# Attention in groups of six heads, keys and values by half the heads, weights split in place

## The chip, the cores and the metric

The kernel runs on the 8 cores of one Trainium2 chip. Each core takes one of 8 batch entries with every weight; the cores do not talk to each other. The time is device microseconds of the slowest core, for one execution. Each core has TensorE (PE), VectorE (DVE), ScalarE (ACT), GpSimd (POOL) and SyncE (SP), which here only issues DMAs. The engines run their own instruction streams in order and meet through semaphores.

## The reference, cut to what matters

A tokenizer, a gated linear attention with a wide output projection, and a soft mixture of experts, on 512 image rows and 128 text rows of 192 features per core.

```python
# tokenizer: x is (8, 3, 512, 192), six frequency bands, W is (192, 6912)
xb = 2 * pi * x[..., None] * freq_bands
h = einsum('bnf,of->bno', concat([sin(xb), cos(xb)], -1).reshape(b, n, -1), W)
h = concat([h, txt], axis=1)                       # (8, 640, 192)
# attention on layernorm(h): 12 heads of 64, G = 4 groups of queries
k, v = x @ Wk, x @ Wv                              # (b, h, n, 64)
q = gelu((x @ Wq[g]) @ Wt[g] + bt[g])              # (g, b, h, n, 64)
q = ln(q) * gt[g] + betat[g]
phi = lambda z: concat([relu(z), relu(-z)], -1)    # 64 -> 128
kv = einsum('bhnd,bhnm->bhdm', phi(k), v)
out = einsum('gbhnd,bhdm->gbhnm', phi(q) / sqrt(128), kv)
out = out / (einsum('gbhnd,bhd->gbhn', phi(q) / sqrt(128), phi(k).sum(2)) + 1e-6)
out = out.transpose(1, 3, 0, 2, 4).reshape(b, n, 3072)
h = h + gelu(ln(out @ Wf + bf) * gf + betaf) @ Wo + bo
# experts: soft dispatch and combine over 32 slots, 8 experts of 24 hidden units
h = h + soft_experts(layernorm(h))
```

## The kernel before, in words

Most products are made in two or three bf16 passes: an operand is split into a high part (its bf16 value) and a low part (the rest), and high x high, high x low and low x high are added in PSUM.

**Tokenizer.** 18 pieces: for each half of the rows `u`, each pair of bands `i` and each cut `c` of the coordinates, 12 blocks of sine and cosine features meet their weights. `PIECES` is the order: for (u, i), all three cuts. ScalarE rounds the turns (`round_turns`, L160) and takes the sines (L166, L167), VectorE reduces (L187, L194) and makes the low parts (L208). Sync loads coordinates and weights in the order of its stream, with waits on `w_lo_ready` where a buffer of the ring of three is used again.

**Keys and values.** `KeysValues` takes 10 steps: for each tile of 128 rows (text first) both halves of the heads. A step projects keys and values of six heads (`project`), makes features, and adds to the sums of keys times values (`accumulate`) in the bank of the half. After the last step the sums go to SBUF (`store_high`, `store_low`). Its weights are loaded into a staging area, ScalarE copies the high part (`high_weights`, L511) and VectorE subtracts (`low_weights`, L542). Beside the steps run the folding of the query weights with `Wt` (`QueryWeights.fold`, L398), 12 duos of two head pairs.

**Attention.** `Attend` works on octets: 8 of the 48 (group, head) columns of a tile, 6 octets a tile, 30 in all, in software-pipelined slots. In slot k TensorE turns octet k (L786, four fp32 transposes), computes the queries of k+4 (L772 to L776, 5 matmuls of 512 columns), attends k-1 (L804 to L806, 24 small matmuls) and fuses k-3 with four chunks of `Wf` (`fuse`, L824, 24 matmuls of 384 columns into two banks that hold a whole tile). ScalarE does GELU (L887), squares (L894), features (L907; 4 instructions, or 8 where the octet holds two groups) and the high part of the outputs (L917). VectorE sums, centres, scales (L951 to L970), divides (L977 to L984) and makes the low part of the outputs (L992). The features are fp32 words; their high part is read in place, as every second half word (the stationary operand of L804 and L805, and an operand of L1081), and the low part is packed (L806). GpSimd computes the reciprocal root (L1072, L1074, a power over 8 columns) and the low features (L1081). Sync issues one transposing DMA an octet (`turn_outputs`, L752). When a tile is fused, its y is moved, normalized, turned, put through GELU and projected by `Wo` (`MOVE_Y` to `ADD`) beside the octets of the next tile.

The slots from -4 to 0 run beside steps 5 to 9 of keys and values (`FIRST`), the others after the last step.

**Output weights.** 24 chunks of `Wf` (384 KB each) and two parts of `Wo` come through a ring of four staging buffers. For each, ScalarE (even) or VectorE (odd, L640) copies the high part, and GpSimd (L651) or, for odd chunks from 11 on, VectorE (L643) subtracts for the low part; `stretches(s)` says how many in which step or slot, and Sync waits for a low part before it loads the buffer again.

## Time and profile before

| | |
|---|---|
| time of the kernel | 374.26 us, median of 3 runs (370.23 to 378.32) |
| the profiled execution | 370.11 us |
| its span on the slowest core | 368.4 us (the eight cores: 362.3 to 368.4) |
| granted clock of TensorE there, mean | 0.958 |
| busy: PE, PEld, DVE, ACT, POOL | 333.4, 239.3, 283.2, 271.2, 185.4 us |
| loads at the start | coordinates 384 KB a chunk, tokenizer weights 576 KB each |
| the chain that ended last | PE 46%, DVE 23%, issue 12%, ACT 9%, DMA 6%, POOL 3% |

The span runs from the first to the last instruction of the core. Busy time is the time in which at least one instruction of the engine was under way; a matmul's record covers its way through the array, so consecutive ones overlap. The granted clock is a share of the upper of TensorE's two levels, 2.4 GHz. L12 is line 12 of the kernel.

### The profile page before, as it was taken

The page shows a single profiled execution, that of the slowest core. Times are in us where ns is not written, and L with a number is a line of the kernel's source. Part 1 is how long each engine was busy: PE and PEld are TensorE (multiplying, and loading weights), DVE is VectorE, ACT ScalarE, POOL GpSimd, SP SyncE. Part 2 cuts the span into 40 slices and gives each one's busy share as a digit, 9 for nine tenths or more (in the row PEclk, how much of TensorE's full clock was granted, in tenths as well). Part 3 has the DMA queues.
Part 4 walks back from the last instruction along what each step waited for, and adds up shares of the span by engine and source line. Part 5 has one row for each costly group of instructions (what it writes and reads, how often), then busy time and mean ns, then how long its engine had stood idle before and what let it go on. Part 6 is the DMA issues. An engine that isn't in the chain of part 4 may idle for free.

```text
span 368.4 us, 7474 instructions; the slowest of 8 cores (362.3 to 368.4 us)
## 1 busy us (share of the span) xinstructions
PE 333.4 (91%) x2831; PEld 239.3 (65%) x2831; DVE 283.2 (77%) x507; ACT 271.2 (74%) x439; POOL 185.4 (50%) x180
## 2 busy tenths in 40 slices
PE   6899988998898775989799999999999998989986
PEld 6886776676676453656456666666766675655864
DVE  1689989979998969999996868777797668635432
ACT  2978789958856799798768997899789986821440
POOL 4000100014878559999976676775667567601000
PEclk9699999999999989899989999999999999999895
DMA  7999936001635004684322121311212233330001
GB/s 192 309 336 259 293 108 173 0 2 43 169 91 172 3 0 117 152 178 118 61 46 43 34 55 30 58 30 34 54 30 50 38 46 44 57 60 0 3 0 53
DMA packets 40836, 32.61 MB, mean 89 GB/s; under 512 B 33824, under 2 KB 35040, under 8 KB 40544
## 3 DMA queue, kind: packets, MB, share of 16 engines
q1 hardware_dynamic: 40800, 32.14, 35.3%
q8 instruction: 22, 0.36, 0.4%
q14 instruction: 14, 0.11, 0.1%
HBM read 23.77 MB, written 0.49 MB: 66 GB/s over the span
## 4 chain that ended last, share of the span: by engine, by line
PE 46%; DVE 23%; issue 12%; ACT 9%; DMA 6%; POOL 3%; SPq 1%; POOLq 0%; DVEq 0%; ACTq 0%
PE banks L824 25%; DVE large L208 3%; DMA large<-in_tok_w 3%; DMA sources<-sources 3%; PE banks L236 3%; PE banks L786 2%; DVE large L187 2%; ACT sources L907 2%; POOL large L651 2%; DVE large L640 2%; DVE sources L956 2%; DVE sources L951 1%; DVE sources L992 1%; DVE sources L970 1%; ACT large L172 1%
## 5 line engine op out<-in xcount | busy, mean ns | idle before, releaser
L824 PE MATMUL banks<-large,sources 128*128 128x384 bf16 x720 | 125.3, 332 | 6.9 <-DMA sources<-sources 3.4
L907 ACT ACTIVATE sources<-banks,fixed 64x512 f32<-64x512 f32 (+1 forms) x160 | 106.7, 667 | 17.9 <-PE banks L786 15.6
L824 PEld LDWEIGHTS banks<-large,sources 128*128 128x128 bf16 x720 | 69.8, 99 | 53.0 <-DMA sources<-sources 6.7
L1081 POOL TENSOR_TENSOR sources<-sources 128x512 bf16<-128x512 f32 x60 | 67.7, 1133 | 35.4 <-ACT sources L907 35.1
L236 PE MATMUL banks<-large 128*128 128x384 bf16 (+1 forms) x288 | 52.7, 340 | 6.8 <-ACT large L166 6.7
L1074 POOL TENSOR_TENSOR sources<-sources,fixed 128x8 f32<-128x8 f32 x30 | 53.5, 1783 | 2.3
L236 PEld LDWEIGHTS banks<-large 128*128 128x128 bf16 (+1 forms) x288 | 39.9, 154 | 17.5 <-issue 8.3
L651 POOL TENSOR_TENSOR large<-large 128x768 bf16<-128x768 f32 (+1 forms) x18 | 35.5, 1980 | 11.9 <-DVE large L640 7.6
L964 DVE TENSOR_REDUCE sources<-sources 128x8 f32<-128x512 f32 x30 | 20.5, 682 | 25.8 <-ACT sources L894 25.7
L302 POOL TENSOR_TENSOR fixed<-fixed 128x2 f32<-128x2 f32 (+1 forms) x3 | 1.3, 425 | 73.5 <-DVE fixed L317 73.5
L992 DVE TENSOR_TENSOR sources<-sources 128x512 bf16<-128x512 f32 x30 | 24.9, 828 | 8.8 <-ACT sources L917 8.8
L894 ACT ACTIVATE sources<-sources 128x512 f32<-128x512 f32 x30 | 18.9, 631 | 14.5 <-DVE sources L956 13.8
L804 PE MATMUL banks<-fixed,sources 128*128 128x65 bf16 x240 | 25.2, 193 | 4.3 <-DVE fixed L567 2.6
L804 PEld LDWEIGHTS banks<-fixed,sources 128*128 128x128 bf16 x240 | 22.2, 98 | 8.6 <-DVE fixed L567 3.1
L805 PE MATMUL banks<-fixed,sources 128*128 128x65 bf16 x240 | 25.2, 193 | 0.0
L806 PE MATMUL banks<-fixed,sources 128*128 128x65 bf16 x240 | 25.2, 193 | 0.0
L187 DVE SCALAR_TENSOR_TENSOR large<-large 128x768 f32<-128x768 f32 x18 | 18.2, 1013 | 7.3 <-ACT large L160 7.3
L805 PEld LDWEIGHTS banks<-fixed,sources 128*128 128x128 bf16 x240 | 22.1, 97 | 2.7
L806 PEld LDWEIGHTS banks<-fixed,sources 128*128 128x128 bf16 x240 | 22.1, 97 | 0.0
L917 ACT ACTIVATE sources<-sources 128x512 bf16<-128x512 f32 x30 | 18.7, 624 | 4.5 <-DVE sources L984 4.5
L166 ACT ACTIVATE large<-large 128x768 f32<-128x768 f32 x18 | 15.1, 837 | 9.0 <-DVE large L194 9.0
L984 DVE TENSOR_TENSOR sources<-banks,sources 128x512 f32<-128x512 f32 x30 | 20.7, 692 | 1.0
(178 smaller groups left out, 681.9 us busy)
## 6 DMA issues: line engine op xcount, KB each, us to landing
large<-in_wf SPq DMA_DIRECT2D x24, 384.0 KB, 3.6
large<-in_tok_w SPq DMA_DIRECT2D x9, 576.0 KB, 10.8
sources<-in_wq_t SPq DMA_DIRECT2D x1, 3072.0 KB, 16.6
large<-in_x SPq DMA_DIRECT2D x6, 384.0 KB, 11.1
sources<-in_kv_w SPq DMA_DIRECT2D x1, 1536.0 KB, 15.3
large<-in_wo SPq DMA_DIRECT2D x2, 288.0 KB, 3.3
sources<-sources SPq DMA_TRANSPOSE x30, 3.1
fixed<-in_bf SPq DMA_DIRECT2D x1, 384.0 KB, 12.8
```

The lines of the kernel that those rows point to most:

```text
L187: nc.vector.scalar_tensor_tensor(out=feat[:, 0:g].rearrange("p c n -> p (c n)"), in0=self.xt[:, u * self.CUTS + c].rearrange("p c n -> p ( ...
L236: last = self.nc.tensor.matmul(out, lhs, rhs, start=i == 0 and c == 0 and k == 0, stop=whole and ends and k == self.SLOTS - 1, skip_group_ ...
L651: self.nc.gpsimd.tensor_tensor(lo, ring, hi, ALU.subtract).then_inc(self.pool_lo, 1)
L804: mm(out, ph, self.kv.hi[:, hd, :], start=c == 0, stop=False, skip_group_check=True)
L805: mm(out, ph, self.kv.lo[:, hd, :], start=False, stop=False, skip_group_check=True)
L806: last = mm(out, pl, self.kv.hi[:, hd, :], start=False, stop=c == self.PAIRS - 1, skip_group_check=True)
L824: last = self.nc.tensor.matmul(self.ps_y[:, half, 0:self.HC], lhs, rhs[:, c, half * self.HC:(half + 1) * self.HC], start=c == 0 and n == 0 ...
L907: last = self.nc.scalar.activation(self.phi[sign * DH:(sign + 1) * DH, k % 2, lo:hi, head, :], self.ps_t[rows, k % 2, lo * P:hi * P].rearr ...
L984: self.nc.vector.tensor_tensor(self.o[:, k % 2].rearrange("p (a h d) -> p a h d", a=2, h=self.PAIRS), v[:, :, :, 0:DH], self.rec[:, k % 2] ...
L992: self.nc.vector.tensor_tensor(self.os[:, k % 2, self.OC:2 * self.OC], self.o[:, k % 2], self.os[:, k % 2, 0:self.OC], ALU.subtract).then_ ...
L1074: self.nc.gpsimd.tensor_tensor(var, var, self.rows.half[:, 0:self.OCT], ALU.pow).then_inc(self.s["q_rstd"], 1)
L1081: self.nc.gpsimd.tensor_tensor(self.phi_lo[:, k % 2, :, head], self.phi[:, k % 2, :, head], self.phi_hi[:, k % 2, :, head], ALU.subtract). ...
```

## The change

1. Steps of keys and values run over the first half of the heads for all five tiles, then over the second half. The sums of the first half are stored after step 5, so attention of the first half can begin beside steps 5 to 9. Their banks are 6 and 1.
2. Attention works on sextets: six heads of one group and one half, 8 a tile, 40 in all; first the four groups of the first half, then those of the second. Slots start at step 1. Turned queries and attended outputs have one PSUM bank each at first, two later; queries have one bank for the first ten fills. `Wf` chunks are loaded in the order `PAIR_ORDER`.
3. Weights of keys, values, fusing and output are split in place: the high part is the upper half word of each fp32 word, with no copy, and the low part is written over the lower half word. GpSimd makes 21 of the 26 low parts of the output weights and VectorE 5 (`LATE` is 17).
4. The output weights are loaded without a ring into the tokenizer's area, as its parts come free.
5. The tokenizer's pieces take all three band pairs of one cut in a row, and the loads follow.

```diff
@@ keys, values and weights
+def halves(words):
+    names = "abcd"[:len(words.shape) - 1]
+    pairs = words.bitcast(BF16).rearrange(f"p {' '.join(names[:-1])} ({names[-1]} two) -> p {' '.join(names)} two", two=2)
+    return (pairs[:, :, :, 1], pairs[:, :, :, 0])
...
-    PIECES = tuple((*step, c) for step, c in itertools.product(STEPS, range(CUTS)))
+    PIECES = tuple((u, i, c) for (u, c), i in itertools.product(STEPS, range(PAIRS)))
...
-        self.w_hi, self.w_lo = weights.take(2, 2 * INNER, dt=BF16), weights.take(2, 2 * INNER, dt=BF16)
+        self.kv_f = weights.take(2, 2 * INNER)
+        self.w_hi, self.w_lo = halves(self.kv_f)
...
-        t, hf = TILE_ORDER[s // 2], s % 2
+        hf, n = divmod(s, TILES)
+        t = TILE_ORDER[n]
...
-    def high_weights(self, act, n):
-        k, cols = self.quarter(n)
-        act.wait_ge(self.w_in, 16)
-        self.nc.scalar.activation(self.w_hi[:, k, cols], self.kv_f[:, k, cols], ACT.Copy).then_inc(self.w_hi_done, 1)
...
-        act.wait_ge(self.summed, self.STEPS - 1 + hf)
+        act.wait_ge(self.summed, TILES * (hf + 1))
@@ output weights
-    LATE = 11
+    LOTS = ((0,), (1, 15, 16, 17), (2, 18), (3, 12, 19, 20), (6, 7, 8, 9, 10, 11), (4, 5), (13, 14, 21, 22, 23), (24,))
+    LATE = 17
...
-        self.staged = arena.take(self.RING, INNER)
-        self.wf_hi, self.wf_lo = (arena.take(self.WF, INNER, dt=BF16) for _ in range(2))
+        self.wf, self.wo = arena.take(self.WF, INNER), arena.take(INNER // P, DIM)
+        self.wf_hi, self.wf_lo = halves(self.wf)
...
+    def load(self, sp):
+        tok = self.tokenizer
+        sp.wait_ge(tok.reduced, tok.PAIRS)
+        self.load_chunks(sp, 0)
+        sp.wait_ge(tok.reduced, 2 * tok.PAIRS)
+        sp.wait_ge(tok.hi_used, 6)
+        sp.wait_ge(tok.lo_used, tok.lows_before(6))
+        self.load_chunks(sp, 1, 15, 16, 17)
...
+        sp.wait_ge(tok.hi_used, len(tok.PIECES))
+        sp.wait_ge(tok.lo_used, tok.lows_before(len(tok.PIECES)))
+        self.load_chunks(sp, 13, 14, 21, 22, 23)
+        sp.dma_start(self.wo, self.a['wo']).then_inc(self.arrived[self.lot(self.WF)], 16)
...
-    def even_highs(self, act, stretches):
...
-    def odd_highs(self, dve, stretches):
...
+    def pool_lows(self, pool, stretches):
         for c in stretches:
             if not self.by_vector(c):
-                _, ring, hi, lo = self.parts(c)
-                pool.wait_ge(self.odd_hi if c % 2 else self.even_hi, c // 2 + 1)
-                self.nc.gpsimd.tensor_tensor(lo, ring, hi, ALU.subtract).then_inc(self.pool_lo, 1)
+                words, hi, lo = self.parts(c)
+                self.wait_in(pool, c)
+                self.nc.gpsimd.tensor_tensor(lo, words, hi, ALU.subtract).then_inc(self.pool_lo, 1)
@@ attention
-    OCT = 8
-    PAIRS = OCT // 2
+    SIX = HALF_HEADS
+    PAIRS = SIX // 2
...
+    def turned_at(self, k):
+        return self.ps[:, 4 if k > G + 1 and k % 2 == 0 else 2]
+    def attended_at(self, k):
+        return self.ps[:, 5 if k > G and k % 2 else 3]
...
-        if k:
-            pe.wait_ge(self.s["o_done"], k)
-        else:
-            pe.wait_ge(self.kv.lo_ready, 2)
+        if self.before_attended(k) >= 0:
+            pe.wait_ge(self.s["o_done"], self.before_attended(k) + 1)
+        if k < self.NO and k % G == 0:
+            pe.wait_ge(self.kv.lo_ready, self.half(k) + 1)
@@ order of the streams
-        TEXT_TURN, LATE_ROWS = 10, 2
-        FIRST_WARMING = 16
+        TEXT_TURN, LATE_ROWS = 10, 1
+        FIRST_WARMING = 18
...
-        FIRST = kv.STEPS - 1 - att.QUERY_LEAD
+        FIRST, LAST_STEP = 1, kv.STEPS - 1
+        FOLDS = (2, 2, 3, 3, 2, 0, 0, 0, 0, 0)
+        LOWS = (3, 3, 2, 2, 2, 1, 1, 1, 1, 1, 1, 2, 2, 2, 2)
...
                 for c in range(tok.CUTS):
                     tok.load_coords(sp, 0, c)
-                    tok.load_weights(sp, c)
-                for c in range(tok.CUTS):
-                    tok.load_coords(sp, 1, c)
-                rows.load(sp)
...
+                    for j in range(tok.PAIRS * c, tok.PAIRS * (c + 1)):
+                        tok.load_weights(sp, j)
+                        if j == tok.PAIRS * c + 1:
+                            tok.load_coords(sp, 1, c)
+                    if c == 1:
+                        rows.load(sp)
...
+                wout.load(sp)
                 for k in range(att.LAST):
-                    wout.load(sp, range(loaded(k), loaded(k + 1)))
                     att.turn_outputs(sp, k)
...
                     if s:
                         kv.accumulate(pe, s - 1)
                     if s >= FIRST:
-                        att.tensor_slot(pe, slot_at(s))
-                kv.accumulate(pe, kv.STEPS - 1)
-                for k in range(1, att.SLOTS.stop):
-                    att.tensor_slot(pe, k)
-                    if k < att.FUSE_LAG:
-                        keep_warm(SPARE_FUSED, 5)
+                        att.tensor_front(pe, slot_at(s))
+                    if s == LAST_STEP:
+                        kv.accumulate(pe, s)
+                    if s >= FIRST:
+                        att.tensor_back(pe, slot_at(s))
```

## Rows read from the trace of the kernel before

**Rows 1.** Windows by stage: length, then busy time (instructions) of each engine, clock, DMA.
```profile
18.00:82.00 64.00, 59.25 (x428) 47.03 (x427) 58.16 (x75) 50.81 (x69) 2.98 (x6) 1.00 0.57 171
146.00:187.00 41.00, 37.15 (x300) 22.81 (x301) 39.77 (x61) 33.28 (x53) 39.66 (x32) 0.92 0.55 119
82.00:187.00 105.00, 86.90 (x815) 59.96 (x814) 97.02 (x166) 83.94 (x145) 85.66 (x62) 0.95 0.40 99
187.00:300.00 113.00, 113.00 (x1055) 76.29 (x1054) 86.35 (x170) 96.85 (x161) 76.06 (x78) 1.00 0.24 42
300.00:338.00 38.00, 35.35 (x331) 24.16 (x330) 23.23 (x55) 19.65 (x32) 15.22 (x15) 1.00 0.25 42
```

**Rows 2.** Timeline of TensorE, one slot: start, length, what.
```profile
233.87 0.60 PE L786 MATMUL banks<-ident,sources 128*128 128x128 f32 x4
234.31 0.38 PE L772 MATMUL banks<-fixed 128*128 128x512 bf16 x1
...
235.39 0.19 PE L804 MATMUL banks<-fixed,sources 128*128 128x65 bf16 x1
...
236.12 4.06 PE L824 MATMUL banks<-large,sources 128*128 128x384 bf16 x24
240.02 0.60 PE L786 MATMUL banks<-ident,sources 128*128 128x128 f32 x4
```

**Rows 3.** Timeline of GpSimd, one slot of the first tile.
```profile
151.38 1.96 POOL L651 TENSOR_TENSOR large<-large 128x768 bf16<-128x768 f32 x1
153.30 0.91 POOL L1072 TENSOR_TENSOR sources<-sources,fixed 128x8 f32<-128x8 f32 x1
154.29 1.97 POOL L1074 TENSOR_TENSOR sources<-sources,fixed 128x8 f32<-128x8 f32 x1
156.23 2.04 POOL L1081 TENSOR_TENSOR sources<-sources 128x512 bf16<-128x512 f32 x2
```

**Rows 4.** Timeline of TensorE where the first tile's last octet is fused.
```profile
183.12 5.74 PE L824 MATMUL banks<-large,sources 128*128 128x384 bf16 x24 [2.20 <-DVE large L643]
```

**Rows 5.** Timeline of ScalarE at the start.
```profile
8.89 0.94 ACT L160 ACTIVATE large<-large 128x768 int32<-128x768 f32 x1 [2.54 <-DMA large<-in_x]
...
15.94 1.16 ACT L172 ACTIVATE large<-large 128x1152 bf16<-128x1152 f32 x1 [0.39 <-DMA large<-in_tok_w]
```

**Rows 6.** Groups of instructions by form: busy us, mean ns, idle time before.
```profile
L1081 POOL TENSOR_TENSOR sources<-sources 128x512 bf16<-128x512 f32 x60 | 67.7, 1133 | 35.4 <-ACT sources L907 35.1
L907 ACT ACTIVATE sources<-banks,fixed 64x512 f32<-64x512 f32 x80 | 61.8, 773 | 11.6 <-PE banks L786 10.5
L1074 POOL TENSOR_TENSOR sources<-sources,fixed 128x8 f32<-128x8 f32 x30 | 53.5, 1783 | 2.3
L907 ACT ACTIVATE sources<-banks,fixed 64x256 f32<-64x256 f32 x80 | 44.9, 561 | 6.3 <-PE banks L786 5.0
L651 POOL TENSOR_TENSOR large<-large 128x768 bf16<-128x768 f32 x17 | 34.2, 2021 | 11.9 <-DVE large L640 7.6 <-ACT large L630 4.3
...
L804 PEld LDWEIGHTS banks<-fixed,sources 128*128 128x128 bf16 x240 | 22.2, 98 | 8.6 <-DVE fixed L567 3.1 <-DVE sources L984 1.9 <-POOL sources L1081 0.9
L806 PEld LDWEIGHTS banks<-fixed,sources 128*128 128x128 bf16 x240 | 22.1, 97 | 0.0
...
L894 ACT ACTIVATE sources<-sources 128x512 f32<-128x512 f32 x30 | 18.9, 631 | 14.5 <-DVE sources L956 13.8
...
L643 DVE TENSOR_TENSOR large<-large 128x768 bf16<-128x768 f32 x7 | 13.3, 1903 | 0.2
...
L1072 POOL TENSOR_TENSOR sources<-sources,fixed 128x8 f32<-128x8 f32 x30 | 11.0, 367 | 10.8 <-DVE sources L964 10.7
...
L640 DVE CAST large<-large 128x768 bf16<-128x768 f32 x12 | 8.9, 745 | 0.0
...
L1089 POOL TENSOR_TENSOR sources<-sources,fixed 128x1 f32<-128x1 f32 x5 | 2.8, 557 | 0.4
```

**Rows 7.** DMA issues of the page: us to landing last.
```profile
sources<-sources SPq DMA_TRANSPOSE x30, 3.1
```

334 lines of the change are left out of this document (168 added, 166 removed).

## The prediction

> **What bounds the kernel now.** I read the windows by stage first [rows 1]. From 187 to 300 us TensorE is busy for 113.00 of 113.00 us, at a granted clock of 1.00 of its upper level, while ScalarE has 96.85, VectorE 86.35 and GpSimd 76.06. From 300 to 338 it is 35.35 of 38. So four of the five tiles of attention and fusing are TensorE's, back to back, and what another engine does there is free as long as it keeps up. Between 82 and 187 it is different: TensorE 86.90 of 105.00, VectorE 97.02 (92%), GpSimd 85.66. In the last part, 146 to 187, GpSimd has 39.66 of 41 and VectorE 39.77. Before that lies the tokenizer, with VectorE 58.16 of 64.
>
> Then one slot of the steady part on TensorE, in order of time [rows 2]. The turn of an octet starts at 233.87, its queries at 234.31, attention at 235.39, fusing at 236.12 and the next turn at 240.02: 0.44 + 1.08 + 0.73 + 3.90 = 6.15 us, with no gap. A tile is six of these and the work on y, 39 us. GpSimd's own timeline at 151 to 158 [rows 3] shows why the slots before 187 are longer: low part of an output weight 1.96, variance 0.91, power 1.97, two low features 2.04, nothing between them, 6.9 us for one octet. The fusing of the last octet of the first tile starts at 183.12 and lasts 5.74, with a wait of 2.20 for a low part on VectorE [rows 4]; so the first tile is fused at 188.9. That time, less what TensorE has already done for later tiles, sets the end, since all behind it is full.
>
> The profiled execution took 370.11 us, its slowest core's span is 368.4. I sum against the 370.1 and scale at the end by the median, 374.26 / 370.11 = 1.011.
>
> **Tokenizer.** The loads are reordered so that a chunk of coordinates serves three pieces in a row. Now the second piece needs the second chunk: ScalarE starts its rounding at 8.89 after 2.54 us idle for it, and the second split of weights starts at 15.94 when its weights land [rows 5]. Afterwards the second piece uses the chunk that is there, and ahead of the weights that land last at 15.9 stand 384 KB less of 2.9 MB (three chunks of coordinates of 384 KB and three weights of 576). At the same rate over some 13.5 us that is 1.8 us earlier. VectorE is the bound from there on, so I count 1.6. The four copies of key and value weights leave ScalarE, which is not the fullest engine; the low parts on VectorE stay. I give that 0.8, the cost of one of them, between 0 and 3.3, all four. The nearest row for one is 0.63 for 512 elements [rows 6], and 256 more at the rate worked out below make 0.84. Sum: 2.4 earlier. Sync's queue: the coordinates of the last cuts stand behind waits for the splits, which VectorE passes long before their pieces; the key and value weights and the query weights come behind one wait more and are needed only past 60 us. The output weights are now issued piece by piece behind tokenizer waits, but no transposing DMA has to leave that queue before 140 us, so it costs nothing.
>
> **The stretch from 82 us to the end of the first tile.** I work it out engine by engine from the sums of before, to the same point: the first tile fused.
>
> VectorE: 12 copies of odd high parts go, 8.9 us; of seven wide low parts, 13.3 us, four stay, so 5.7 go [rows 6]. The sextets bring more but narrower operations up to that point (15 sums instead of 13, at three quarters the width), which I count as nothing. 97.0 - 8.9 - 5.7 = 82.4.
>
> GpSimd: 21 low parts instead of 18 at 2.02 add 6.1. Roots: 13 instead of 11. One column takes 0.557 and eight 1.783, so six are 1.43 by the line between them; with the 0.37 of the addition ahead of each, 13 x 1.80 - 11 x 2.15 = -0.3. Low features: 22 at three quarters of 1.133 are 18.7, against 18 x 1.133 = 20.4: -1.7. 85.7 + 6.1 - 0.3 - 1.7 = 89.8. The low part now reads its high part and writes its result at every second half word; no row has that on the output. Low features read so already, 2.2 ns an element against 2.6 for the output weights with packed operands [rows 6], so I take 2.02. The ends are 1.70, at the low features' rate, and 4.0, if each half word written costs a turn of its own; the features' row is the nearer one, and it shows no cost of the step.
>
> TensorE: no matmul is added. It needs at most its 86.9, and 14 more heads of queries are not yet done at that point (below). ScalarE loses 12 copies and gains short operations; the features stay 32 per tile at (0.773 + 0.561) / 2 = 0.667 against 16 and 16 of the two widths, the same sum. It stays under 84.
>
> So GpSimd is the fullest, 89.8 us. Of its 19.3 us of idle time there, 11.9 were waits of low parts for high parts [rows 6], which no longer exist as an instruction: the output weights are in SBUF before it starts, and it can work from 80 us on. It starts when the tokenizer's last rows are done, and if it never waited, the first tile would be fused at 82 - 2.4 + 89.8 = 169.4. If its share stayed at 85.7 of 105, it would be 79.6 + 110 = 189, no gain. VectorE at its present 92% would need 82.4 / 0.924 = 89. The steps are uneven (folding of query weights early, fusing beside key and value steps from the ninth on), and adding for each step its fullest engine gives me about 96. I take 3 us of idle time for GpSimd and 2 us for TensorE's last fusing behind it: 169.4 + 5 = 174.4, say 175, between 169 and 184. Against 188.9 that is 13.9 us, 2.4 of it from the tokenizer.
>
> **What is late next.** Sextets reach that point with less done ahead. Queries: 15 sextets are 90 heads, 13 octets were 104. 14 heads x 1.08 / 8 = 1.9 us. Turns: 66 heads against 72, 0.3; attention 60 against 64, 0.4. TensorE owes 2.6 us more. The rest is TensorE's, the same columns in the same time: 24 octets or 32 sextets of fusing at 3.90 or 2.93. A sextet's slot is 0.33 + 0.81 + 0.55 + 2.93 = 4.61, and the tile eight of them with the same work on y, 39 us.
>
> Does the rest of the chip follow at 4.6 us? ScalarE now takes 96.85 / 113 x 39 = 33.4 us a tile. Its three other operations of a slot, 0.63 each, lose 128 elements at (0.773 - 0.561) / 256 us, 0.11, and come 24 times a tile instead of 18: 12.5 us for 11.3. That makes 34.6 of 39. The slack falls from 0.9 to 0.55 us a slot. The outputs: low part in VectorE's slot, DMA transpose 3.1 us [rows 7], fusing at the end of TensorE's next slot. It is the third wide operation of VectorE's slot, done some 2.4 us into it by my estimate; plus 3.1 is 5.5, against 4.61 + 1.69 = 6.3 for the start of the fusing. It holds by 0.8, where the octet's 6.15 + 2.25 holds by over 2. I charge 1 us in all, between 0 and 8. Two banks for the attended outputs instead of one are a help I count as nothing, since TensorE waits for nothing there. In the drain the slots are shorter than now and the same chain closer; shorter last steps against more waits, nothing.
>
> **Sum.** 370.1 - 13.9 + 2.6 + 1 = 359.8, -2.8%. Scaled: 364.
>
> The small addition on GpSimd takes 0.91 us beside a busy VectorE [rows 3], against 0.37 in the mean [rows 6]. The Trainium skill, GPSIMD Engine Reference, Key points, says that GpSimd shares its SBUF interfaces with VectorE and contends with instructions that have two SBUF inputs. By that, three more subtractions on GpSimd also lengthen what VectorE does; by the row the lengthened times are already in the means I use.
>
> **Rivals.**
> (1) The stretch shortens little. Early turns and attended outputs have one bank each, key and value steps hold both chains in one order, and each engine waits for the other in turn. Then the first tile is fused at 184: 370.1 - 4.9 + 2.6 + 1 = 368.8, scaled 373. For it: VectorE at 92% left TensorE 18 us idle though neither was full. Against: what goes is taken off the two fullest engines.
> (2) Slower: ScalarE and the output chain become the bound of the steady part. If a sextet's slot with its share of y is 5.6 instead of 39 / 8 = 4.88, 32 slots cost 23: 359.8 - 1 + 23 = 382, scaled 386. It loses against now from 4.88 + 11.3 / 32 = 5.2 us a slot on. For it: ScalarE is at 86% already, and y's second part keeps it until TensorE's slot ends. Against: it waits for TensorE's turns now.
> (3) The moving operand. Weights of fusing and projecting are now read as every second half word. No row shows a moving operand of bf16 read so. The nearest: an fp32 transpose moves 128 columns in 0.44 / 4 = 0.11 us, 0.86 ns a column, where fusing moves packed bf16 at 0.1625 us for 384, 0.42 [rows 2]. If steps of 4 bytes cost what fp32 costs, fusing takes 117 us more: 477, scaled 482. If the step is free, 0. I take 0, by the nearer row: the stationary load of features read with the same step takes 98 ns, the packed one 97 [rows 6].
> The Trainium skill, SBUF — State Buffer, The DMA port swizzle, says that strided access is free while at least two accesses hit a 16-byte line; four do here. By that rule the cost is 0, by the fp32 row it would be 117 us.
> (4) Better: GpSimd never waits. The first tile is fused at 169.5 and nothing stalls: 370.1 - 19.4 + 2.6 = 353.3, scaled 357.
>
> **Chances.** Forecast 0.52, with its own range 358 to 370; rival 1 0.26, rival 2 0.09, rival 3 0.05, rival 4 0.08. A difference of under 2% is not told from none, that is 366.8 scaled. Faster by more: four fifths of the forecast, rival 4 and a little of rival 1, 0.52. Slower by more: rivals 2 and 3 and an edge of rival 1, 0.15. Between: 0.33. The range 354 to 378 leaves out rivals 2 and 3 and the edges.
>
> **What would show it.** The fusing of the first tile's last sextet should end near 175. GpSimd should be full from 80 us to there, with hardly a wait for a high part. Fusing should still take 3.9 us per 24 matmuls, so 2.93 per 18. From there to 300 TensorE should have no idle time. ScalarE should round the second piece before 7 us. Wrong: fusing at 5.9 per 18 is rival 3; TensorE idle behind DMA or features in the steady part is rival 2; GpSimd idle in the stretch is rival 1.

## The result, and the profile after

Over six executions of each, the changed kernel takes 375.27 us (373.64 to 378.56), the kernel before 370.74 (368.30 to 378.32). The ratio is 1.015, interval 1.011 to 1.019: slower by 1.5%, small but clear of noise, where I had forecast 2.8% faster. The profiled execution took 373.9 us, its slowest core's span is 372.0.

Windows of the changed kernel by stage, columns as in [rows 1], core 4:

```profile
18.00:82.00 64.00, 63.81 (x398) 51.98 (x397) 54.11 (x65) 43.88 (x56) 2.68 (x4) 0.81 0.82 263
146.00:187.00 41.00, 41.00 (x360) 26.32 (x359) 35.31 (x70) 31.90 (x55) 35.59 (x35) 0.86 0.18 35
82.00:187.00 105.00, 98.04 (x849) 66.61 (x847) 90.75 (x180) 77.23 (x145) 82.92 (x75) 0.82 0.18 43
187.00:300.00 113.00, 111.75 (x1041) 75.20 (x1040) 88.42 (x213) 96.43 (x173) 75.68 (x97) 1.00 0.25 40
300.00:338.00 38.00, 36.09 (x332) 23.70 (x331) 26.97 (x66) 25.83 (x46) 21.60 (x26) 1.00 0.29 47
```

The clock, the third column from the right, is the news. Against the 1.00 and 0.95 of [rows 1], the tokenizer and the stretch behind it run at a granted clock of 0.81 and 0.82, between the chip's two levels. All eight cores of this execution do so, from some point between 13 and 18 us on. TensorE is now full where it was not: 63.81 of 64 in the tokenizer, 41.00 of 41 before 187. GpSimd, which I had taken for the bound, has 35.59 of 41. Behind 187 the clock is 1.00 again: it rose at 175 to 177 us, with TensorE busy all the while.

TensorE's timeline, start and length: fusings of the first tile, in answer to [rows 4], and one steady slot, in answer to [rows 2]:

```profile
139.53 3.71 PE L866 MATMUL banks<-large,sources 128*128 128x384 bf16 x18
...
164.89 3.71 PE L866 MATMUL banks<-large,sources 128*128 128x384 bf16 x18
170.42 3.71 PE L866 MATMUL banks<-large,sources 128*128 128x384 bf16 x18
175.96 3.28 PE L866 MATMUL banks<-large,sources 128*128 128x384 bf16 x18
...
180.76 3.22 PE L866 MATMUL banks<-large,sources 128*128 128x384 bf16 x18
...
255.84 0.49 PE L829 MATMUL banks<-ident,heads 128*128 128x128 f32 x3
256.17 0.33 PE L815 MATMUL banks<-fixed 128*128 128x384 bf16 x1
...
257.52 3.23 PE L866 MATMUL banks<-large,sources 128*128 128x384 bf16 x18
260.59 0.38 PE L829 MATMUL banks<-ident,heads 128*128 128x128 f32 x2
```

The steady slot is 4.75 us: 0.33 for the turn, 0.81 and 0.54 for queries, attention and the edge of y as forecast, and 260.59 - 257.52 = 3.07 for 18 fusing matmuls, not 2.93. In the first tile there is a fusing every 5.53 us at the clock of 0.81, so that the tile is fused at 184.0 and not at 175.

ScalarE at the start, in answer to [rows 5], and groups of instructions (busy us, mean ns | idle before), in answer to [rows 6]:

```profile
6.04 1.76 ACT L177 ACTIVATE large<-large 128x768 int32<-128x768 f32 x2 [3.73 <-DMA large<-in_x]
...
13.95 1.15 ACT L189 ACTIVATE large<-large 128x1152 bf16<-128x1152 f32 x1
```

```profile
L951 ACT ACTIVATE sources<-banks,fixed 64x384 f32<-64x384 f32 x160 | 106.7, 667 | 24.5 <-PE banks L829 22.2
L1125 POOL TENSOR_TENSOR sources<-sources 128x384 bf16<-128x384 f32 x80 | 69.8, 877 | 40.1 <-ACT sources L951 39.7
L1118 POOL TENSOR_TENSOR heads<-heads,fixed 128x6 f32<-128x6 f32 x40 | 56.9, 1422 | 3.1
L680 POOL TENSOR_TENSOR large<-large 128x768 bf16<-128x768 f32 x20 | 31.2, 1578 | 0.0
```

The second piece is rounded right behind the first, and the second split of weights starts at 13.95 instead of 15.94. Features take 667 ns, the root of six columns 1.42 us, as interpolated. The low part that reads and writes every second half word takes 1.58 us; I had 2.02, and GpSimd's fastest ones took 1.64 us before and 1.47 now.

The low clock meets single pairs of cores (0 and 1, 2 and 3, ...), not in every execution, and each such pair then has a mean clock near 0.90. For each kernel I give the time of the slowest core, the share of pairs near 0.90 over its executions ("low pairs"), and the mean span of the cores that are free of it ("free cores"). Executions in which a whole die stood near 0.80, at about 400 us, occur in the kernel before too (3 of 72) and are left out of these counts, and a ratio compares only executions that do not stand out as slow, so it need not be the quotient of the two medians. By this, the changed kernel had 17 low pairs of 24, free cores of 363.5 and low cores of 371.3. The kernel before, in 72 executions beside the experiments, had 1 low pair of 276 and free cores of 366.1.

The experiments ran in four batches, each beside the kernel before: sections 1 and 2 below, sections 3 and 4 on another chip, section 5 on the chip of the first, section 6 on a third. That matters, since the share of low pairs differs much between batches: one kernel with the changed tokenizer and 18 warming matmuls had 2 low pairs of 16 in the first batch (section 2) and, with a pause that changed nothing, 34 of 40 in the third (section 5). Low pairs are compared best within a batch.

### The profile page after: what moved, and what is told of

It is laid out like the page before. It is cut to its first block, busy times and chain, and to the rows that moved or that the text cites. A ratio compares the mean times of both kernels' runs of the same rounds, so it can differ in the third digit from the quotient of the medians.

```text
span 372.0 us, 7801 instructions; the slowest of 8 cores (367.6 to 372.0 us)
## 1 busy us (share of the span) xinstructions
PE 350.0 (94%) x2865; PEld 248.8 (67%) x2865; DVE 281.8 (76%) x571; ACT 265.1 (71%) x452; POOL 188.4 (51%) x223
## 4 chain that ended last, share of the span: by engine, by line
PE 68%; DVE 11%; ACT 7%; DMA 7%; issue 5%; SPq 0%; POOL 0%; DVEq 0%; ACTq 0%
PE banks L866 26%; PE banks L253 13%; DMA sources<-sources 5%; PE banks L265 3%; ACT sources L951 2%; PE banks L829 2%; PE banks L418 2%; DVE heads L1000 2%; DMA large<-in_tok_w 2%; PE banks L900 1%; DVE fixed L345 1%; PE banks L1597 1%; PE banks L846 1%; PE banks L815 1%; PE banks L847 1%
## 5 line engine op out<-in xcount | busy, mean ns | idle before, releaser
L951 ACT ACTIVATE sources<-banks,fixed 64x384 f32<-64x384 f32 x160 | 106.7, 667 | 24.5 <-PE banks L829 22.2
L1125 POOL TENSOR_TENSOR sources<-sources 128x384 bf16<-128x384 f32 x80 | 69.8, 877 | 40.1 <-ACT sources L951 39.7
L1118 POOL TENSOR_TENSOR heads<-heads,fixed 128x6 f32<-128x6 f32 x40 | 56.9, 1422 | 3.1
L1008 DVE TENSOR_REDUCE heads<-heads 128x6 f32<-128x384 f32 x40 | 22.0, 550 | 23.2 <-ACT heads L938 23.2
L1000 DVE SCALAR_TENSOR_TENSOR heads<-heads 128x384 f32<-128x384 f32 x40 | 29.0, 725 | 0.0
L1036 DVE TENSOR_TENSOR sources<-sources 128x384 bf16<-128x384 f32 x40 | 22.2, 555 | 8.2 <-ACT sources L961 8.1
L938 ACT ACTIVATE heads<-heads 128x384 f32<-128x384 f32 x40 | 20.9, 523 | 7.8 <-DVE heads L1000 6.5
L961 ACT ACTIVATE sources<-sources 128x384 bf16<-128x384 f32 x40 | 20.8, 520 | 6.5 <-DVE sources L1028 6.4
L846 PEld LDWEIGHTS banks<-fixed,sources 128*128 128x128 bf16 x240 | 22.9, 99 | 3.7 <-POOL sources L1125 1.0
L847 PEld LDWEIGHTS banks<-fixed,sources 128*128 128x128 bf16 x240 | 22.7, 99 | 2.4
L1028 DVE TENSOR_TENSOR sources<-banks,heads 128x384 f32<-128x384 f32 x40 | 22.3, 557 | 1.6 <-DVE heads L1024 0.2
```

Of the source, the lines that this page charges most:

```text
L846: mm(out, ph, self.kv.hi[:, hd, :], start=n == 0, stop=False, skip_group_check=True)
L847: mm(out, ph, self.kv.lo[:, hd, :], start=False, stop=False, skip_group_check=True)
L951: last = self.nc.scalar.activation(self.phi[sign * DH:(sign + 1) * DH, k % 2, :, head, :], self.turned_at(k)[rows, 0:self.PAIRS * P].rearr ...
L1000: self.nc.vector.scalar_tensor_tensor(out=q, in0=self.total[:, k % 2].unsqueeze(2).broadcast_to([P, self.SIX, DH]), scalar=1.0 / DH, in1=q ...
L1028: self.nc.vector.tensor_tensor(self.o[:, k % 2].rearrange("p (h d) -> p h d", h=self.SIX), v[:, :, 0:DH], self.rec[:, k % 2].unsqueeze(2). ...
L1036: self.nc.vector.tensor_tensor(self.os[:, k % 2, self.OC:2 * self.OC], self.o[:, k % 2], self.os[:, k % 2, 0:self.OC], ALU.subtract).then_ ...
```

## The experiments

**1. The start of TensorE.** Warming matmuls are ones whose result nobody uses; they keep TensorE at work until its first piece is ready. In the changed kernel, 4 of them instead of 18; in the kernel before, 26 instead of 16.

```
-        FIRST_WARMING = 18
+        FIRST_WARMING = 4
```

> The changed kernel with 4 warming matmuls instead of 18, so that TensorE has been idle for some 6 us when the first piece comes, as it was for 2.9 us before. Theory A (the granted clock of 0.81 from 14 to 175 us comes from the start: the changed kernel goes into its first pieces at a clock of 1.00, the one before at 0.50): the first pieces run at 0.50, the tokenizer then at 1.00, keys and values start near 79 us instead of 82, and the time is 5 to 10 us less than the changed kernel's. Theory B (it comes from the load, above all from the output weights' DMAs beside the tokenizer): 0.81 from some point before 40 us on, and the time stays within 2 us of the changed kernel's.

> The kernel before with 26 warming matmuls instead of 16, which bridge the 2.9 us of idle time ahead of the first piece. Theory A (the start decides): a granted clock of 0.81 from about 15 us on, in the tokenizer and behind it, and 3 to 8 us more than before. Theory B (the load decides): the clock stays at 1.00 and the first pieces come 1 to 2 us earlier, so the time is the same or up to 2 us less.

The changed kernel with 4: 371.64 us, ratio to before 1.0032 (1.0006 to 1.0058), no low pair of 36, free cores 366.6. The kernel before with 26: 370.47, ratio 1.0003 (0.9987 to 1.0019), 1 low pair of 40. So a slow start goes with no low clock, and a warm start of the kernel before does not bring it. But neither is proof: this batch had few low pairs even where both the change and its warm start were there (2 of 16, section 2), and it had no unaltered changed kernel.

**2. The step of the moving operand.** In the kernel before, the fusing's weights read with a step of two elements (the output's columns come out in another order); in the changed kernel, the fusing's weights read packed (it then takes high and low parts of other columns, as many matmuls of as many columns). The output of either is not the reference's; the work is the same.

```
-   rhs[:, c, half * self.HC:(half + 1) * self.HC],
+   rhs[:, c, half:half + INNER - 1:2],
```

> The kernel before in which fusing reads its moving operand at every second bf16: even columns into the first bank, odd ones into the second, so the columns of y come in another order than the bias and gains behind them and the output is not the reference's. Same matmuls, same values. Theory S (the step costs 7.8 ns a matmul of 384 columns, as 3.06 us for 18 against 3.90 for 24 suggests): 24 matmuls take 4.09 us instead of 3.90, a tile 40.2 instead of 39.1, and the time is 5.0 to 5.6 us more. Rival (the longer matmul comes from something else in the changed kernel): 3.90 and no difference. If a step of 4 bytes cost what fp32 costs it would be 7.8 us per 24.

> The changed kernel in which fusing reads the same words as packed bf16: the first 768 half words of a chunk as high part and the last as low part, which mixes high and low parts, so the output is not the reference's. All instructions and waits are those of the changed kernel. Theory S: 18 matmuls take 2.93 us instead of 3.06 where the clock is 1.00, nothing changes where it is 0.81, and the time is 4 to 5 us less than the changed kernel's. Rival: 3.06 as now. As the operands' values differ, the granted clock may differ too; I compare the slots at 1.00 first.

The kernel before with the step: 375.72, ratio 1.0119 (1.0062 to 1.0177), free cores 370.0 for 366.0. The changed kernel without it: 367.02, ratio 0.9879 (0.9813 to 0.9944), 2 low pairs of 16, free cores 360.3 for the 363.5 of the result. The price of the step is 3 to 4 us of free cores in either. The fusing matmuls, durations in ns, least, median and most: in the kernel before and with the step, between 187 and 300 us; in the changed one, there and in the first tile at 0.81; last, packed at 0.81 (a run of section 5):

```profile
L824 PE MATMUL banks<-large,sources x418: 323/326/524, 186.7 to 298.0; 128*128 128x384 bf16 x140
```

```profile
L824 PE MATMUL banks<-large,sources x409: 330/332/343, 186.7 to 299.9; 128*128 128x384 bf16 x137
```

```profile
L866 PE MATMUL banks<-large,sources x397: 330/332/344, 186.8 to 299.9; 128*128 128x384 bf16 x199
...
L866 PE MATMUL banks<-large,sources x89: 365/369/369, 139.7 to 168.2; 128*128 128x384 bf16 x89
```

```profile
L868 PE MATMUL banks<-large,sources x90: 364/372/372, 139.7 to 168.4; 128*128 128x384 bf16 x90
```

A duration overlaps the next one's start; from start to start it is 3.07 / 18 = 170 ns against 162.5, 8 ns more for 384 columns at a clock of 1.00. At 0.81 the matmuls take 369 ns with the step and 372 packed, and a sextet comes every 5.53 us with it (164.89 to 170.42 above) and every 5.54 packed: there the step costs nothing.

**3. What else brings the low clock.** The changed kernel once more beside the others, then with its output and fusing weights loaded only after the tokenizer's; and the kernel before with the tokenizer part of the change alone (order of pieces, order of loads, 18 warming matmuls).

```
         def load(self, sp):
+            sp.wait_ge(tok.hi_used, len(tok.PIECES))
```

> The changed kernel unaltered, next to the others on one chip. In its own profile all eight cores had a granted clock of 0.81 from 14 to 175 us, and 17 of 24 pairs of cores over six runs had a mean clock near 0.90. Theory L (the changed kernel brings it, by its warm start together with its operands): again at least half of the pairs near 0.90, slowest core 374 to 376, ratio 1.010 to 1.020; free cores 363.5. Theory X (it hangs on the chip or on chance, and the earlier runs were an unlucky chip): at most 2 pairs in 16, slowest core 367 to 369, ratio 0.990 to 0.998, and only the step of the moving operand (some 5 us) is the change's own fault.

> The changed kernel, with the loads of output and fusing weights put off until the tokenizer has its weights split. Theory D (the low clock comes from those 7 MB of loads running beside the tokenizer's matmuls and the warm start): clock 1.00 there, no pair near 0.90, slowest core 367 to 369. Theory L (the start and the operands decide, not the loads): as many low pairs as the unaltered kernel beside it, same median within 1.5 us, perhaps up to 3 us later where GpSimd's first low parts wait for their weights.

> The kernel before, with only the change's tokenizer part: order of pieces and loads, key and value weights loaded behind, 18 warming matmuls. My sum had 1.6 us for it: ratio 0.994 to 0.998 and the second piece's rounding by ScalarE before 7 us, first keys and values projected at 77 instead of 78.9. Rival T (the tokenizer part alone is enough for the low clock): pairs near 0.90 in at least a third of the cases, slowest core 374 to 378, ratio 1.01 to 1.02.

The changed kernel: 375.93, ratio 1.0082 (1.003 to 1.0133), 24 low pairs of 44, free cores 363.7. With late loads: 379.97, ratio 1.0248 (1.0207 to 1.0289), 15 of 20, free cores 369.6; its GpSimd waited 16.5 us for fusing weights. The kernel before with the tokenizer part: 373.56, ratio 1.0058 (1.0035 to 1.0081), 23 of 44, free cores 364.3. So the loads are not the cause, and the tokenizer part, with the start that it brings, is enough without the rest of the change (23 of 44 against 0 of 84 of the kernel before beside it): it makes the free cores 1.8 us faster and the kernel slower. In one and the same execution of the changed kernel, core 0 is free and core 6 is low:

```profile
14.00:16.00 2.00, 1.11 (x7) 0.47 (x5) 1.44 (x2) 2.00 (x3) 0.00 (x0) 1.00 0.99 306
24.00:82.00 58.00, 53.49 (x388) 41.97 (x387) 52.69 (x71) 43.67 (x61) 5.62 (x8) 1.00 0.89 279
82.00:146.00 64.00, 54.64 (x526) 38.35 (x527) 56.69 (x111) 46.09 (x90) 49.83 (x43) 0.92 0.13 34
146.00:187.00 41.00, 37.99 (x339) 24.03 (x338) 37.27 (x73) 31.48 (x55) 37.59 (x37) 0.96 0.20 38
...
14.00:16.00 2.00, 1.61 (x9) 0.65 (x6) 1.44 (x2) 2.00 (x3) 0.00 (x0) 0.82 0.94 284
24.00:82.00 58.00, 58.00 (x364) 46.84 (x363) 48.01 (x58) 39.97 (x52) 2.67 (x4) 0.81 0.84 261
82.00:146.00 64.00, 57.03 (x491) 40.26 (x490) 55.74 (x112) 45.25 (x92) 47.64 (x41) 0.80 0.17 47
146.00:187.00 41.00, 40.21 (x354) 25.77 (x353) 35.32 (x70) 31.80 (x54) 36.30 (x34) 0.87 0.21 35
```

The upper four rows are core 0, the lower four core 6. In 24 to 82 us core 0's TensorE has 4.5 us of slack; at 0.81 it has none, and does 364 instructions where core 0 does 388. The low cores end at 372, the free ones at 363.7.

**4. GpSimd's order.** Low parts handed over earlier.

```
-        LOWS = (3, 3, 2, 2, 2, 1, 1, 1, 1, 1, 1, 2, 2, 2, 2)
+        LOWS = (4, 4, 4, 3, 2, 1, 1, 1, 1, 1, 1, 1, 1, 1)
```

> The changed kernel with the low parts of the output weights handed to GpSimd earlier (4, 4, 4, 3, 2, then one a slot, instead of 3, 3, 2, 2, 2, 1, 1, 1, 1, 1, 1, 2, 2, 2, 2). Theory I (GpSimd is the fullest engine and its 8 us idle in the first steps are paid back by slots of 5.5 to 6 us before the first tile is fused): the fusing of the last two sextets is back at 3.1 to 3.3, first tile fused 2 to 3 us earlier at the same clock, ratio to the unaltered kernel beside it 0.992 to 0.995. Theory C (VectorE slowed by GpSimd early loses there what is gained later): no difference, within 0.7 us.

376.12, 15 low pairs of 20, free cores 363.5, as in the unaltered kernel (363.7). GpSimd's wait for a mean sum on VectorE, 9.9 us before, is 7.9 now; its waits for features grew from 6.7 to 12.4. Nothing was gained, as theory C had it. GpSimd's waits at that place are not what the end hangs on.

**5. A pause in the middle, or a slow start.** TensorE held before the second piece; or 8 warming matmuls.

```
+                    if n == 1:
+                        pe.wait_ge(tok.reduced, 3)
                     tok.multiply_high(pe, n)
```

> The changed kernel, with TensorE held before the tokenizer's second piece until VectorE has reduced the third (some 2 us of idle time at 12 to 14 us, where the low clock begins). Theory P (a TensorE that works through 8.8 to 16 us without a gap at full clock is what the low clock follows; the kernel before always had a gap or a slow start there): no more than 1 pair of 16 near 0.90, the free cores lose under 1 us for the pause (363.5 to 364.5), slowest core 365 to 367, ratio 0.985 to 0.990, which would be faster than both kernels. Rival Q (the gap does not matter): half of the pairs near 0.90, slowest core 375.

> The changed kernel with 8 warming matmuls instead of 18, so TensorE idles some 1.7 us before its first piece instead of 0.6. Theory P: the low pairs become rare (at most 4 of 16) if the first piece starts at full clock and none if it starts at 0.50; free cores 363.5 in the first case, 366 in the second (as with 4 matmuls). Rival Q: half of the pairs low, 375.

> The kernel before with the tokenizer part of the change (23 of 44 pairs low, free cores 364.3, median 373.6 without the pause) and the same pause. Theory P: no low pairs, free cores 364.5 to 365, slowest core 367 to 368, ratio 0.988 to 0.994. Rival Q: 373.5 as without the pause.

> The changed kernel with the fusing's moving operand packed (it takes high and low parts of other columns for that, the same number of matmuls and columns), and the same pause. What the step of 4 bytes costs in the changed kernel, against the paused kernel beside it: 32 sextets x 18 matmuls x (170.3 - 162.5) ns = 4.5 us, less what is not TensorE's: free cores 359.5 to 361, ratio to before 0.974 to 0.980. If the step cost nothing there, the two would be within 1 us.

The pause did not take the low clock away: 376.6, ratio 1.0153 (1.0104 to 1.0202), 14 low pairs of 16; with the kernel before and the tokenizer part 374.08, ratio 1.0085 (1.0056 to 1.0114), 14 of 16; packed 372.13, ratio 1.0043 (1.0018 to 1.0067), 34 of 40. Theory P fell. The slow start did it: 368.11, ratio 0.9931 (0.9904 to 0.9957), no low pair of 40, in the batch in which the others had 62 of 72; free cores 363.7. Windows of its core 0, then of core 0 of the paused kernel:

```profile
8.00:10.00 2.00, 0.64 (x2) 0.68 (x3) 1.82 (x3) 1.63 (x3) 0.00 (x0) 0.51 0.99 290
...
12.00:14.00 2.00, 2.00 (x8) 2.00 (x8) 1.97 (x3) 2.00 (x3) 0.00 (x0) 0.50 1.09 310
...
16.00:18.00 2.00, 2.00 (x14) 1.17 (x12) 2.00 (x2) 1.74 (x3) 0.00 (x0) 1.00 1.01 340
```

```profile
10.00:12.00 2.00, 2.00 (x15) 2.00 (x14) 0.72 (x1) 1.91 (x3) 0.00 (x0) 1.00 0.98 328
12.00:14.00 2.00, 0.96 (x6) 0.67 (x5) 1.97 (x3) 2.00 (x4) 0.00 (x0) 0.98 1.06 335
14.00:16.00 2.00, 1.78 (x10) 0.99 (x11) 1.44 (x3) 2.00 (x3) 0.00 (x0) 0.81 0.93 271
```

The slow start spends 8 to 14 us at 0.50 and is back at 1.00 by 16, with 8 matmuls in 2 us where there are 14 later. On six of the eight cores the clock column reads 1.00 from the first piece on, yet each matmul there takes 0.25 to 0.32 us, twice the usual; so I go by the time of a matmul below, and not by that column. The slow start costs this kernel nothing: both kinds of start have free cores of 363.7. The packed pair of runs gives the step once more: 364.4 - 360.3 = 4.1 on free cores, 372.5 - 368.5 = 4.0 on low ones.

With 4 warming matmuls the free cores had been at 366.6, 2.9 us later, though the first tile is fused nearly as early (at 176.9 in the mean of the cores, against 176.4). The chain of waits on core 7 of that run shows where most of it goes, and one fusing of the run with 8, at the same place of the second tile, stands under it:

```profile
223.29 0.48 DVE sources L1036
223.77 0.02 issue
223.78 4.32 DMA sources<-sources
228.10 0.05 issue
```

```profile
223.29 3.24 PE L866 MATMUL banks<-large,sources 128*128 128x384 bf16 x18 [0.25 <-DMA sources<-sources]
```

The transposing DMA of one output a tile took 4.32 us, and TensorE waited 1.4 to 1.7 us for it in each of four tiles; in the run with 8 it was issued at 220.07, took some 3.2, and TensorE waited 0.25 to 0.8. Over the eight cores, TensorE's waits for these DMAs from 180 us on are 4.0 to 6.1 us with 4 warming matmuls and 2.1 to 3.5 with 8. It is the chain whose slack I had put at 0.8 us. Why it took longer in that run is open.

**6. When the full clock begins, and the sum without both costs.** Changed kernel, 26 warming matmuls and the first piece held until ScalarE has rounded the first split weights; changed kernel, 12; changed kernel, 8 and packed; the kernel before with the tokenizer part, 8.

```
+                    if n == 0:
+                        pe.wait_ge(tok.w_hi_ready, 1)
                     tok.multiply_high(pe, n)
```

> The changed kernel with 26 warming matmuls, and the first piece on TensorE held until ScalarE has rounded the first split weights (11.2 us instead of 8.8), so that it starts warm and at about the time at which the kernel before starts it. Theory W (what counts is when after the start the first piece runs at full clock; the kernel before with 26 warming matmuls started it at 11.7 and had 1 low pair of 40): at most 2 low pairs of 16, slowest core 367 to 369. Rival V (any start at full clock in the changed kernel brings the low clock, whenever it comes): at least half of the pairs low, 375 to 377.

> The changed kernel with 12 warming matmuls, between the 8 that gave no low pair of 40 (368.1) and the 18 that gave 28 of 48 (375.9). If the first piece starts at 0.50 in all cores, as with 8: no low pair, 368 to 369. If it starts at full clock: low pairs in at least a third, slowest core 374 to 376; free cores 363.5 in both.

> The changed kernel with 8 warming matmuls and the fusing's moving operand packed (high and low parts of other columns, the same matmuls and columns): both unforeseen costs away. If my sum for the schedule holds (370.1 to 359.8, a ratio of 0.972), this gives 0.975 to 0.984 with free cores at 360.3 and the slowest at 363 to 365. If the schedule itself was worth less than I summed, 0.985 to 0.99 or more.

> The kernel before with the tokenizer part of the change and 8 warming matmuls: what that part is worth without the low clock. I summed 1.6 us for the reordering. Free cores 364.3 with 18 warming matmuls against 366.0 before, so ratio 0.994 to 0.997, slowest core 368.5 to 369.5, no low pair. If the slow start of TensorE costs what the reordering gives: ratio 0.998 to 1.002.

The held start: 367.03, ratio 0.987 (0.9803 to 0.9937), 2 low pairs of 20. But TensorE had idled up to 2.4 us by then, and in the profiled execution four cores began slowly, so it is only half a test of theory W. The one pair whose two cores both began at full clock, 6 and 7, was the low one. Core 7:

```profile
10.00:12.00 2.00, 0.74 (x6) 0.55 (x5) 0.46 (x1) 1.66 (x2) 0.00 (x0) 1.00 0.94 335
12.00:14.00 2.00, 2.00 (x14) 2.00 (x14) 1.97 (x3) 1.90 (x3) 0.00 (x0) 1.00 1.01 320
14.00:16.00 2.00, 2.00 (x14) 1.79 (x13) 1.03 (x2) 1.80 (x2) 0.00 (x0) 1.00 0.97 298
16.00:18.00 2.00, 2.00 (x13) 1.09 (x11) 2.00 (x2) 2.00 (x4) 0.00 (x0) 0.84 0.99 330
```

It works at 1.00 without a gap from 12 us on and falls in 16 to 18. That this one pair fell speaks against theory W. It does not show that the fall moves with the start: the unaltered kernel, at work from about 9 on, fell at 14 on most cores, but at 15 to 17 on four cores of its first profile. With 12 warming matmuls: 368.43, ratio 0.9922 (0.9884 to 0.996), 3 low pairs of 40, most cores starting slowly.

Taken together, over the profiled executions of the changed kernel and of all kernels with its tokenizer part, pair by pair: where both cores worked at full clock between 10 and 14 us (0.15 to 0.17 us busy for each matmul, against 0.19 to 0.33 on slow cores), 25 of 35 pairs were low; where one or both began slowly, 2 of 25. Much of it remains open: the packed kernel had 2 low pairs of 16 in the first batch, with all four pairs of its profiled execution starting at full clock and none low, and, with a pause that does nothing for its neighbours, 34 of 40 in the third, on the same chip.

Packed, with 8: 368.51 in the median of four executions, two of which had a low pair; ratio from the others 0.9804 (0.9706 to 0.9901), free cores 359.9. The kernel before with the tokenizer part, with 8: 374.16, ratio 1.0121 (1.0021 to 1.0221), 5 low pairs of 20, free cores 366.0, as before: what the reordering gives (364.3 with 18), the slow start takes back there. And I had expected no low pair: a slow start makes them rarer, it does not rule them out. The low pair of the profiled packed run with 8 had begun slowly on both cores (0.31 us a matmul) and fell at 18 to 20 us.

## Why the prediction was wrong

Its sum had no term for the granted clock of the tokenizer, and a zero where the step of the moving operand has a price. These two carry the sign. A third part is the schedule itself, which was worth less than its sum.

**Tokenizer, 1.6 us for the loads: the size held on free cores, and what came with it was not in the sum.** The second piece and the second split moved as forecast, and the free cores from 366.1 to 364.3 with the tokenizer part alone (1.8). But I had read the kernel before as having a clock of 1.00 there and took that as given. The window of 8 to 18 us, before and after, tells what I had not looked at:

```profile
8.00:18.00 10.00, 7.29 (x27) 7.13 (x28) 5.42 (x7) 8.21 (x10) 0.00 (x0) 0.66 0.99 310
```

```profile
8.00:18.00 10.00, 7.71 (x43) 5.84 (x44) 7.88 (x9) 9.18 (x11) 0.00 (x0) 0.92 1.01 316
```

Before, TensorE idled ahead of its first piece and began it slowly: 27 matmuls at 0.66. The changed one starts warm and early: 43 at 0.92. Then most pairs of cores fall to 0.81, most of them at 13 to 15 us, and stay there until 173 to 179 us. The first tile is fused at 183 to 184 on the low cores of the profiled execution, and at 176 with the slow start. The step that failed is the one left out: "a chunk of coordinates serves three pieces in a row" also makes TensorE's start a denser one. Priced by its removal alone (8 warming matmuls for 18): 375.9 to 368.1, 7.8 us of the slowest core. The two figures are from different batches; by the ratios to the kernel beside each, 1.008 and 1.015 against 0.993, it is 5.6 to 8.1 us. The 0.8 for the four copies of key and value weights was not measured by itself.

The Trainium skill, TensorE: Matmul & The Clock Gate, Part 1, has a peak-current limiter that takes a die to 13/16 of the clock when three of its cores run dense matmuls, and holds it while the load lasts. The level agrees, 0.81. Here it took single pairs of cores, not in every execution, and it let go at 173 to 179 us in the middle of a TensorE that is 100% busy.

**The moving operand, rival 3: its mechanism holds, its price does not.** I took 0, by the row of the stationary load (98 and 97 ns); its other end was 117 us. It is 8 ns of 162 a matmul at full clock and nothing at 0.81: 32 x 18 x 8 ns = 4.6 us behind the first tile, and 4 measured on free cores (366.0 to 370.0; 364.4 to 360.3; 363.7 to 359.9 in the slow start). The row I had gone by was of the stationary side, and the stationary load indeed costs nothing in steps (95 to 97 ns after). The bounds held, the choice of an end did not: one part in twenty of the commonest matmul is 4 us, over a third of the 10.3 that I was forecasting.

The Trainium skill, SBUF — State Buffer, The DMA port swizzle, lets strides be free while two accesses hit a 16-byte line. The trace does not agree for the moving operand at full clock, 170 ns against 162; the measurement decides.

**The stretch to the first tile, 188.9 to 175: near in time where the clock is 1.00, and in part by luck.** The eighth fusing ended at 175.9 (core 0 with 8 warming matmuls), 174.7 (packed, core 0) and 177.3 (packed, first run). That the profiled execution ends the tile at 184.0, rival 1's number, is the clock's doing. But 188.9 was a late core of the kernel before: its eight cores end the tile at 185.9 to 189.9, 187.5 in the mean. With 8 warming matmuls they do at 174.7 to 179.9, 176.4 in the mean; packed, the free cores at 175.3 and 176.4. So 11 to 12 us are there of the 13.9.

The engine that I had named was the wrong one. The stretch on core 0 with 8 warming matmuls:

```profile
80.00:176.00 96.00, 82.39 (x796) 56.02 (x795) 87.53 (x163) 71.54 (x133) 81.07 (x69) 0.98 0.15 37
```

I had GpSimd as the fullest, with 89.8 us, and VectorE at 82.4. It is VectorE with 87.53 and GpSimd with 81.07. GpSimd's low part takes 1.58 us instead of 2.02, 9 us over the 21 of them, a term that I had put on its worse side. Nor was GpSimd full from 80 us on: in the profiled run it waited 9.9 us for VectorE's means and 8.3 at the tokenizer's end, and moving its work there earlier gained nothing. That the stretch shortened because the copies and three wide low parts left VectorE (100.9 us busy from 80 us to the first tile before, 87.5 after) fits these rows, but no run put them back, so it is argued and not shown.

**Backlog, 2.6 us: right. Steady stalls, 1 us: too small.** From the first tile's end to the last instruction the forecast leaves 359.8 - 1.7 - 175 = 183.1 us, with 1.7 for what lies around the span. Core 0 of the packed kernel with a slow start needed 359.7 - 174.7 = 185.0, where the slowest core before had needed 368.4 - 188.9 = 179.5. Of the 5.5 us more, 2.4 are TensorE's work (174.3 us busy against 171.9: the backlog) and 3.1 its idle time, where I had charged 1; its waits for the transposing DMA alone grew from 1.5 to 3.6. In the mean of the free cores of the two packed kernels this part is 5.6 and 7.5 us longer than before, against 3.6 in the sum. The charge had its place right (the closest chain) and its size too small; with 4 warming matmuls these waits were up to 6.1 us. Rival 2's price, TensorE bound by ScalarE throughout, did not come: ScalarE has 96.43 of 113.

**The sum again.** Forecast ratio 0.972. Without both unforeseen costs 0.980, from two executions, with an interval (0.971 to 0.990) that still holds the forecast. The free cores say less: from 366.0 to 360.3 and from 366.4 to 359.9 us, 1.6 and 1.8%. So the schedule itself gave 1.6 to 2.0%, and the missing part is 2 to 3 us in the stretch and 2 to 4 behind it. With the step 0.993. With the low clock 1.008 to 1.015. So the change as it stands loses some 1%, and with one number altered (8 warming matmuls) it gains 0.7% (0.4 to 1.0); the held start, 1.3% (0.6 to 2.0), is not told from that. That 375.3 lies inside my range of 354 to 378 is no merit: the range was scaled by a median of 374.26 for the kernel before, from three executions, where six give 370.74.

**Chances.** I had 0.15 on slower, on rivals that all named another mechanism or another size. Nothing of the forecast allowed for the state of the clock, though the kernel before showed one already: 0.95 in 82 to 187 [rows 1].

**What stays open.** What sets off the low clock is narrowed, not settled. In 15 profiled executions it went with pairs whose two cores both start at full clock (25 of 35 against 2 of 25); the loads beside the tokenizer and a gap of 1.3 us at 13 us play no part. Whether the order of the pieces adds anything beyond the start was not shown. The kernel before with 26 warming matmuls also started at full clock, at about 11 to 12 us, on seven of eight cores, and had 1 low pair of 40; but it ran in the first batch, in which the packed kernel had only 2 of 16. Beside a run with many low pairs, this kernel would decide it. Why the batches differ is open too.

## What to carry to other kernels

When an edit closes an idle stretch of TensorE on all cores, ask what the granted clock was before and after that stretch, and look at it by core, since the mean over executions hides a state that meets pairs. If another engine is the bound behind it, try the slow start: with 8 warming matmuls it cost the changed kernel nothing and was worth 6 to 8 us, but the free cores were 1.7 us later with it in the kernel before with the new tokenizer, and 2.9 later with 4 warming matmuls (both between batches). And price a layout change of the moving operand on the operand itself, with the commonest matmul's count: 8 ns on each of 720 matmuls, and half of the schedule's gain was gone. Compare ends and starts as means over the cores, too: one late core made a stretch look 1.4 us longer than it was.

## What the runs showed of the hardware

- A granted clock of 0.81 for pairs of cores, in most cases from 13 to 15 us until 173 to 177, in 17 of 24 pairs of the changed kernel and 1 of 276 of the kernel before. A low core ends 7 to 10 us later than a free one in the changed kernel (371.3 against 363.5 in the result, 370.3 against 363.7 with 12 warming matmuls, 371.7 against 362.1 with the held start), 4 to 6 later in the kernel before with its tokenizer (368.9 to 372.1 against 364.3 to 366.0).
- In a slow start the clock column can read 1.00 while each matmul takes twice its usual time: 0.25 to 0.32 us against 0.15 to 0.17, on six of eight cores with 8 warming matmuls.
- A moving operand of bf16 in steps of 4 bytes: 170 ns from start to start for 384 columns against 162 packed at a clock of 1.00; at 0.81 no difference (durations of 369 and 372 ns).
- GpSimd's subtraction with its high part and its result in steps of two half words: 1.58 us for 768 elements a partition in the mean, where packed it took 2.02 [rows 6]. The fastest took 1.47 and 1.64. How much of the difference is the operands' and how much what VectorE does beside it was not separated. On VectorE the same operation takes 1.06 us beside GpSimd's root of six columns and 1.66 beside its low part and addition:

```profile
156.72 1.06 DVE L672 TENSOR_TENSOR large<-large 128x768 bf16<-128x768 f32 x1
...
162.25 1.66 DVE L672 TENSOR_TENSOR large<-large 128x768 bf16<-128x768 f32 x1
```

- A transposing DMA of one output took 2.8 us in the median, but some 3.2 at one place of the tile and 4.32 there in one run, and the slowest of an execution 3.7 to 4.6 us in four runs.
